# Edge counts: two blocks in one accumulator area, source one-hots on VectorE

### What does this kernel compute?

```python
def _gcn_layer(x, src, dst, norm, W, b, n_nodes):
    h = x @ W
    msg = h[src] * norm[:, None]
    out = jax.ops.segment_sum(msg, dst, num_segments=n_nodes)
    return out + b
...
x = x + _L0_gnn_ref(_layernorm(x, axis=-1), edge_index, ...)      # three such layers, gelu between them
x = x + _L0_ffn_ref(...)
x = x + _L1_gnn_ref(...)
x = x + _L1_ffn_ref(...)
```

### What was edited?

Two blocks (a pair) now share one accumulator area of 25 tiles by 20 destinations. The first block's product fills the area with zeros beyond its 12 keys; the second is accumulated into a window of 12 within the area, at an offset of 0 to 8 that TensorE reads from a table made once. VectorE adds the area of 500 elements to the counts in one instruction. The source one-hots of a pair are made by VectorE in one 16-bit instruction, and GpSimd's are gone. There are four buffers of one-hots, and the additions are placed between one-hots three pairs ahead. TensorE puts one pair into the middle of a dense tile and one behind it.

```diff
-AW = 4 * P + 2 * WIN
+QW = 20
+AW = 4 * P + 2 * QW
+KBUF = 4
...
-        def source_columns(m, t):          # GpSimd
-            if m >= 2:
-                g.wait_ge(quad_mm, 4 * (m - 1))
-            for j in range(4):
-                ins = g.tensor_scalar(src1h[:, m % 2, j, :], iota_w[:, :], srctab[:, t + j:t + j + 1], None,
-                                      ALU.is_equal)
-            ins.then_inc(src_1h, 1)
...
-        def quad(c, k):                    # TensorE
-            m = Q0[c] + k
+        def pair(c, k, p):
+            m = 2 * (Q0[c] + k) + p
+            if p == 0:
+                i = 2 * (QLO[c] + k)
+                _, second[0] = nc.values_load_multi_w_load_instructions(
+                    pair_tab[0:1, i:i + 2], engines=(mybir.EngineType.PE,), min_val=0, max_val=QW - WIN,
+                    skip_runtime_bounds_check_because="clamped to the window when the table is made")
             pe.wait_ge(src_1h, m + 1)
             pe.wait_ge(key_1h, m + 1)
-            for j in range(4):
-                i = 4 * m + j
-                if i >= 2:
-                    pe.wait_ge(added, i - 1)
-                pe.matmul(ps[:, 6 + j % 2, 0:KEYS], src1h[:, m % 2, j, :],
-                          key1h[:, m % 2, j // 2, :, j % 2], start=True, stop=True).then_inc(quad_mm, 1)
+            if m >= 2:
+                pe.wait_ge(added, m - 1)
+            both = ps[:, 6 + m % 2, 0:TILES * QW]
+            pe.matmul(both, src1h[:, m % KBUF, :, 0], key1h[:, m % KBUF, :, :, 0].rearrange("p t w -> p (t w)"),
+                      start=True, stop=False, skip_group_check=True)
+            pe.matmul(both.rearrange("p (t w) -> p t w", w=QW)[:, :, bass.ds(second[0][p], WIN)],
+                      src1h[:, m % KBUF, :, 1], key1h[:, m % KBUF, :, 0:WIN, 1],
+                      start=False, stop=True, skip_group_check=True).then_inc(pair_mm, 1)
...
+                    if between and (q, h) == (1, 0):     # in dense_tile
+                        between()
...
-                    dense_tile(n, i, True)
+                    if 6 <= i < 6 + quads:
+                        dense_tile(n, i, True, lambda: pair(n + 1, i - 6, 0))
+                        pair(n + 1, i - 6, 1)
+                    else:
+                        dense_tile(n, i, True)
                     if i == 3 and n:
                         y_products(n - 1)
-                    if 6 <= i < 6 + quads:
-                        quad(n + 1, i - 6)
...
-        def key_columns(m, t):             # VectorE
-            if m >= 2:
-                v.wait_ge(quad_mm, 4 * (m - 1))
-            v.tensor_tensor(key1h[:, m % 2, :, :, :],
-                            keytab[:, t:t + 4].rearrange("p (a b) -> p a b", b=2).unsqueeze(2)
-                            .to_broadcast([P, 2, KEYS, 2]),
-                            iota_key[:, :, :].unsqueeze(1).to_broadcast([P, 2, KEYS, 2]),
-                            ALU.is_equal).then_inc(key_1h, 1)
-
-        def add_quad(c, m):
-            _, at = nc.values_load_multi_w_load_instructions(
-                off_tab[0:1, 4 * m:4 * m + 4], engines=DVE, min_val=0, max_val=AW - WIN,
-                skip_runtime_bounds_check_because="clamped to the strip when the table is made")
-            for j in range(4):
-                i = 4 * m + j
-                window = counts[c % 2][:, :, bass.ds(at[j], WIN)]
-                v.wait_ge(quad_mm, i + 1)
-                if i:
-                    v.wait_ge(added, i)
-                v.tensor_tensor(window, ps[:, 6 + j % 2, 0:KEYS].rearrange("p (t w) -> p t w", t=TILES), window,
-                                ALU.add).then_inc(added, 1)
+        def key_columns(c, i):
+            m, t = 2 * Q0[c] + i, 4 * QLO[c] + 2 * i
+            if m >= KBUF:
+                v.wait_ge(pair_mm, m - KBUF + 1)
+            v.tensor_tensor(src1h[:, m % KBUF, :, :], srctab[:, t:t + 2].unsqueeze(1).to_broadcast([P, P, 2]),
+                            iota_src[:, :, :], ALU.is_equal).then_inc(src_1h, 1)
+            v.tensor_tensor(key1h[:, m % KBUF, :, 0:WIN, :],
+                            keytab[:, t:t + 2].unsqueeze(1).unsqueeze(1).to_broadcast([P, TILES, WIN, 2]),
+                            iota_key[:, :, :, :], ALU.is_equal).then_inc(key_1h, 1)
+
+        def add_pair(c, i, places):
+            m = 2 * Q0[c] + i
+            window = counts[c % 2][:, :, bass.ds(places[i % 2], QW)]
+            v.wait_ge(pair_mm, m + 1)
+            if m:
+                v.wait_ge(added, m)
+            v.tensor_tensor(window, ps[:, 6 + m % 2, 0:TILES * QW].rearrange("p (t w) -> p t w", t=TILES), window,
+                            ALU.add).then_inc(added, 1)
+
+        def add_strip(c):
+            pairs, places = 2 * QN[c], None
+            for i in range(pairs):
+                if i % 2 == 0:
+                    m = 2 * Q0[c] + i
+                    _, places = nc.values_load_multi_w_load_instructions(
+                        off_tab[0:1, m:m + 2], engines=DVE, min_val=0, max_val=AW - QW,
+                        skip_runtime_bounds_check_because="clamped to the strip when the table is made")
+                add_pair(c, i, places)
+                if i + 3 < pairs:
+                    key_columns(c, i + 3)
...
-            key_columns(0, 4 * QLO[0])
-            for k in range(QN[0]):
-                if k + 1 < QN[0]:
-                    key_columns(k + 1, 4 * (QLO[0] + k + 1))
-                add_quad(0, k)
+            for i in range(3):
+                key_columns(0, i)
+            add_strip(0)
```

More of the change, by code:

```diff
@@ L181, in _build @@
     made = union[:, 3072:7168]
-    src1h = made[:, 0:512].bitcast(BF16).rearrange("p (s j w) -> p s j w", s=2, j=4)
-    key1h = made[:, 512:1712].bitcast(BF16).rearrange("p (s a w b) -> p s a w b", s=2, a=2, b=2)
-    iota_key = made[:, 2912:3212].bitcast(FP16).rearrange("p (w b) -> p w b", b=2)
+    src1h = made[:, 0:512].bitcast(BF16).rearrange("p (s w b) -> p s w b", s=KBUF, b=2)
+    key1h = made[:, 512:2512].bitcast(BF16).rearrange("p (s t w b) -> p s t w b", s=KBUF, t=TILES, b=2)
+    iota_src = made[:, 2512:2640].bitcast(FP16).rearrange("p (w b) -> p w b", b=2)
+    iota_key = made[:, 2912:3212].bitcast(FP16).rearrange("p (t w b) -> p t w b", t=TILES, b=2)
     keytab = made[:, 3212:3420].bitcast(FP16)
     ident_bf = made[:, 3420:3484].bitcast(BF16)
-    srctab = made[:, 3484:3900]
+    srctab = made[:, 3484:3692].bitcast(FP16)
     spread = union[:, 9216:9344]
@@ L201, in _build @@
     gspread = slot0[:, 5224:6056].rearrange("p (k g j) -> p k g j", k=2, j=GE)
+    base_2 = slot1[:, 6144:6560]
     tmpc = hb_tail[:, 0:1248].rearrange("p (k t) -> p k t", k=3)
@@ L235, in _build @@
     held_tab = sb("held_tab", [1, SUBS], I32)
-    off_tab = sb("off_tab", [1, 4 * Q0[STRIPS]], I32)
+    off_tab = sb("off_tab", [1, 2 * Q0[STRIPS]], I32)
+    pair_tab = sb("pair_tab", [1, SUBS // 2], I32)
     gstat = sb("gstat", [P, 2, GE])
@@ L288, in _build @@
         sem(n) for n in ("first_row", "hi_done", "r1_done", "mid_done", "lo_done"))
-    zeroed, src_1h, key_1h, quad_mm, added = (sem(n) for n in ("zeroed", "src_1h", "key_1h", "quad_mm", "added"))
+    zeroed, src_1h, key_1h, pair_mm, added = (sem(n) for n in ("zeroed", "src_1h", "key_1h", "pair_mm", "added"))
     cleared = sem("cleared")
@@ L376, in _ @@
         for c in range(STRIPS):
-            sp.wait_ge(added, 4 * Q0[c + 1])
-            sp.dma_start(counts_out[c], counts[c % 2][:, :, WIN:WIN + CW[c]]).then_inc(stored[c % 2], 16)
+            sp.wait_ge(added, 2 * Q0[c + 1])
+            sp.dma_start(counts_out[c], counts[c % 2][:, :, QW:QW + CW[c]]).then_inc(stored[c % 2], 16)
         sp.wait_ge(stored[0], 16 * 4)
@@ L386, in _ @@
                 sp.wait_ge(s_mm, n - 1)
-                sp.dma_start(counts[n % 2][:, :, WIN:WIN + CW[c]], counts_out[c]).then_inc(loaded[n % 2], 16)
+                sp.dma_start(counts[n % 2][:, :, QW:QW + CW[c]], counts_out[c]).then_inc(loaded[n % 2], 16)
             if n == 2 * STRIPS + 1:
@@ L466, in _ @@
         ins.then_inc(limits_set, 1)
-        g.iota(iota_key[:, :, :], [[1, KEYS], [0, 2]], base=0, channel_multiplier=0,
+        g.iota(iota_key.rearrange("p t w b -> p (t w) b"), [[1, KEYS], [0, 2]], base=0, channel_multiplier=0,
+               allow_small_or_imprecise_dtypes=True).then_inc(tables_made, 1)
+        g.iota(iota_src, [[1, P], [0, 2]], base=0, channel_multiplier=0,
                allow_small_or_imprecise_dtypes=True).then_inc(tables_made, 1)
         g.tensor_copy(ident_bf[:, :], ident[:, :]).then_inc(tables_made, 1)
+        g.memset(made[:, 512:2512], 0.0).then_inc(tables_made, 1)
         def zero(c):
@@ L502, in _ @@
         g.wait_ge(plan_ready, 1)
-        g.wait_ge(tables_made, 2)
         for k in range(TILES):
-            if k < QN[0]:
-                source_columns(k, 4 * (QLO[0] + k))
             less_hi(k, first_rows[:, k, :], h_in[0][:, k, :, :])
@@ L513, in _ @@
         for n in range(2 * STRIPS + 1):
-            c = n + 1
```

(78 more changed lines are left out.)

### What did one profiled run look like?

How to read it: one execution, slowest core, us unless ns; L and a number is a source line. 1 busy time by engine, 2 the same in 40 slices (tenths; PEclk the granted TensorE clock), 3 DMA queues, 4 the chain that set the end, 5 groups by cost and what they waited for, 6 DMA issues and landing times.

```text
span 2563.7 us, 31459 instructions
## 1 busy us (share of the span) xinstructions
PE 2227.0 (87%) x10936; PEld 1622.6 (63%) x10983; DVE 1173.8 (46%) x3135; ACT 459.5 (18%) x652; POOL 947.0 (37%) x1219
## 2 busy tenths in 40 slices
PE   4135777768999999999999999969999999996997
PEld 4102333334644554677777777759999999996776
DVE  6975666664000000133433333346767676762122
ACT  0010110101211100023323233321211111111221
POOL 1299988994101300000000000056666666660200
PEclk9998999999999999999999999979999999997999
DMA  4001111112331232300000001133333333321000
GB/s 104 0 1 52 52 52 52 39 39 72 103 103 39 72 110 62 106 1 1 11 11 1 11 1 40 38 95 104 96 90 97 93 97 92 98 65 34 11 20 20
DMA packets 110245, 139.87 MB, mean 55 GB/s; under 512 B 16113, under 2 KB 95930, under 8 KB 109962
## 3 DMA queue, kind: packets, MB, share of 16 engines
q1 hardware_dynamic: 86842, 79.72, 9.9%
q0 software_dynamic: 19968, 57.96, 8.3%
q10 hardware_dynamic: 3280, 0.21, 0.1%
HBM read 110.69 MB, written 27.16 MB: 54 GB/s over the span
## 4 chain that ended last, share of the span: by engine, by line
PE 80%; DVE 8%; issue 4%; POOL 4%; ACT 2%; DMA 1%; DVEq 1%; SPq 0%; PEld 0%; POOLq 0%; PEldq 0%; ACTq 0%
PE ps L642 23%; PE ps L835 14%; PE ps L852 10%; PE ps L770 7%; PE ps L787 7%; PE ps L810 6%; PE ps L951 3%; PE ps L937 3%; PE ps L662 3%; DVE hbs L1328 2%; PE ps L624 2%; DVE slot L1328 2%; POOL hau L489 2%; POOL hbs L495 1%; PE ps L748 1%
## 5 line engine op out<-in xcount | busy, mean ns | idle before, releaser
L549 POOL DMA_INDIRECT hau<-node_table,idx_src x416 | 395.9, 952 | 991.7 <-issue 870.0
L835 PE MATMUL ps<-hbs,hau 128*128 128x256 f32 x1600 | 407.7, 381 | 0.0
L852 PE MATMUL ps<-hau 128*128 128x192 f32 x1664 | 339.6, 331 | 22.3 <-issue 15.7
L489 POOL TENSOR_SCALAR hau<-iota_w,hau 128x128 bf16<-128x128 f32 x472 | 311.9, 676 | 76.4 <-PE ps L624 44.0
L852 PEld LDWEIGHTS ps<-hau 128*128 128x128 f32 x1664 | 293.8, 192 | 45.9 <-issue 17.0
L835 PEld LDWEIGHTS ps<-hbs,hau 128*128 128x128 f32 x1600 | 295.6, 191 | 22.7
L1514 DVE TENSOR_TENSOR hau<-ps,hau 128x384 f32 x416 | 231.2, 556 | 168.8 <-PE ps L852 156.7
L624 PE MATMUL ps<-hau 128*128 128x300 bf16 x472 | 136.2, 323 | 166.9 <-DVE slot L1328 63.7
L642 PE MATMUL ps<-slot,hau 128*128 128x512 bf16 (+2 forms) x1180 | 238.2, 354 | 3.7 <-DVE slot L1328 2.5
L1469 DVE SCALAR_TENSOR_TENSOR hbs<-ps,rout,hbs 128x256 f32<-128x256 f32 x200 | 88.9, 480 | 324.1 <-PE ps L770 324.1
L624 PEld LDWEIGHTS ps<-hau 128*128 128x128 bf16 x472 | 44.8, 98 | 267.6 <-DVE slot L1328 105.5
(11 more groups left out here) (252 smaller groups left out, 2529.4 us busy)
## 6 DMA issues: line engine op xcount, KB each, us to landing
slot<-counts SPq DMA_DIRECT2D x4, 3200.0 KB, 12.3
hbs<-counts SPq DMA_DIRECT2D x3, 3200.0 KB, 13.1
hau<-node_table,idx_src POOLq DMA_INDIRECT x416, 2.8
counts<-slot SPq DMA_DIRECT2D x2, 3200.0 KB, 11.1
counts<-hbs SPq DMA_DIRECT2D x2, 3200.0 KB, 11.3
hbs<-in_x SPq DMA_DIRECT2D x2, 3072.0 KB
counts<-slot SPq DMA_DIRECT2D x2, 2400.0 KB, 9.6
hbs<-counts SPq DMA_DIRECT2D x2, 2400.0 KB, 10.7
```

The costliest lines, as they stand in the source:

```text
L489: ins = g.tensor_scalar(src1h[:, m % 2, j, :], iota_w[:, :], srctab[:, t + j:t + j + 1], None, ALU.is_equal)
L549: g.indirect_dma_start(out=ring[:, q % SLOTS, t % 4, :], out_offset=None, in_=node_table[:, :], in_offset=bass.IndirectOffsetOnAxis(ap=idx ...
L835: mm = pe.matmul(ps[:, 4 + tile % 2, 0:D], sums[:, h * RELS + r, p0:p0 + P], rw[h][:, r, :], start=(i == 0), stop=(i == HALVES * RELS - 1))
L852: mm = pe.matmul(ps[:, t % 4, h * MW:(h + 1) * MW], ring[:, q % SLOTS, t % 4, h * P:(h + 1) * P], spots[:, t % MBUF, :], start=True, stop= ...
```

### How long did it take before?

| | |
|---|---|
| median of three runs | 2564.28 us (2562.83 to 2565.35) |
| the profiled execution's own time | 2565.37 us |
| its span | 2563.7 us |
| PE busy | 2227.0 us (87%) |
| DVE busy | 1173.8 us (46%) |
| POOL busy | 947.0 us (37%) |
| ACT busy | 459.5 us (18%) |
| mean granted TensorE clock | 0.975 |

### Faster or slower?

Faster: a run takes 4.1% less time than it did.

The changed kernel takes 2460.04 us (median, 2458.81 to 2462.56), beside 2564.82 us of the kernel before in the same comparison: a ratio of 0.9594, 95% interval 0.9577 to 0.961. The profiled execution's span is 2457.1 us.

The account below looks back on a forecast made before the run. Edge counting was to set the pace until about 614 us, through VectorE's period and, in the first strip, GpSimd. Savings of 42 us there and 67 over 100 quads, 109 less 20 for hand-overs and table steps, gave 2475 us (2440 to 2520).

Parts of the forecast that it names:

- a saving of 89 us: Whole kernel: the 109 us from first strip and quads, less 20 us taken off, leading to 2475 us.
- the quads: The 100 groups of four edge blocks behind the first strip: each saves 0.67 us, 67 us together.
- the first strip: First strip of edge counting: runs from 133.81 us over 18 x 2.45 to about 178, 42 us earlier than 220.56.
- The period of 2.45 us: VectorE's edge counting after the change: about 2.45 us for four blocks, where it was 3.12 us.
- an addition's share: VectorE, per pair: one addition of 500 elements, some 0.60 to 0.65 us.
- the key one-hot: VectorE, per pair: the key one-hot halves from 0.77 to about 0.37 us.
- the source one-hot: VectorE, per pair: 256 elements at the rate of the keys, about 0.2 us.
- The allowance of 20 us: Taken off the 109 us for TensorE-VectorE hand-overs with only two accumulators and for the new table steps.
- the waits: VectorE's additions: no longer back to back, so the wait of 0.21 us on each goes.
- The saving of 109 us: Edge counting, before the allowance: 42 us from the first strip plus 67 us from the other 100 quads.
- A way to a slower time: TensorE could stop its products at each register load of the second window's offsets; slower overall was given 0.04.

### Why the kernel got faster, and where the prediction was right or wrong

The prediction of 2475 us (2440 to 2520) was right in direction and held the measured 2460.04 us in its range. Of its steps two missed in opposite directions, and an allowance was hardly needed: it forecast a saving of 89 us, the quads gave 11 more, the first strip 16 less, and of the 20 us taken off almost nothing was used, which makes the 104.7 us found ahead of the end of the counting.

**The main cause.** Behind the first strip VectorE sets the pace of the edge counts, and its period for four edge blocks (a quad) fell from 3.12 to 2.34 us. It had four additions of 300 elements one behind the other, each 0.47 us and held 0.20 us until the addition before it had landed; it now has two of 500 elements, 0.68 us each, with one-hots between them in which the wait runs out. Over the 100 quads behind the first strip that is 78 us of the 104.7. The other 26 us are at the start: there GpSimd, with source one-hots and residuals to make, was the slower engine and had cleared the second strip's counts only at 220.56 us; now they are clear at 172.96 us, and the strip is free to start when VectorE is done with the first, at 194.19 us. Behind the counting next to nothing changed (1947 us to the end, 1949 before).

**That the parts need one another.** With the source one-hots moved to VectorE alone the kernel took 2591.0 us, 25 us more than before: VectorE had 3.43 us for four blocks. With the additions spaced by one-hots as well it took 2521.6 us (2.88 us for four blocks), and with the shared area on top 2460.0. With the shared area and the spacing but the source one-hots on GpSimd it took 2519.3 us, since GpSimd then worked without a pause. GpSimd was close behind VectorE already before the change: from 299.70 to 328.23 us it made source one-hots (2.62 us for a quad) and residuals (0.67) without idle time, 3.24 us for a quad. The windows from 300 to 420 us of these five kernels, before, moved alone, moved and spaced, shared area with GpSimd's one-hots, and after (busy us and instructions of PE, PEld, DVE, ACT, POOL; granted clock; DMA share; GB/s), show the pace-setter change hands:

```profile
300.00:420.00 120.00, 85.09 (x381) 36.51 (x387) 88.20 (x176) 8.73 (x21) 108.96 (x155) 0.99 0.08 28
```
```profile
300.00:420.00 120.00, 79.23 (x347) 33.97 (x353) 89.62 (x189) 6.62 (x17) 25.30 (x18) 0.97 0.08 28
```
```profile
300.00:420.00 120.00, 96.38 (x422) 39.24 (x429) 100.44 (x277) 13.27 (x34) 31.25 (x25) 1.00 0.16 55
```
```profile
300.00:420.00 120.00, 101.59 (x444) 46.16 (x451) 83.14 (x157) 12.84 (x31) 120.00 (x162) 1.00 0.16 56
```
```profile
300.00:420.00 120.00, 113.83 (x508) 52.78 (x516) 96.55 (x242) 14.08 (x35) 38.04 (x27) 1.00 0.22 74
```

In the second line VectorE sets the pace with only 89.62 of 120 us busy, since its own waits between additions, and the start of a turn in which it has little to do, count as idle; in the fourth GpSimd is busy for all of the 120 us. TensorE's work in the stretch rises with the pace, to 113.83 us.

**The period of 2.45 us: right in kind, a little high.** The prediction took about 0.60 to 0.65 us for an addition's share, 0.37 for the key one-hot and 0.2 for the source one-hot; for four blocks these terms add up to 2.34 to 2.44 us, and it wrote 2.45. In the trace they start 0.59, 0.38 and 0.20 us apart, 1.17 us for a pair and 2.34 for four blocks, the low end of its own terms. The 16-bit operations kept the pace of the old ones in the new shapes (600 elements in 0.46 us, where 1200 took 0.77), and the waits went as forecast, since one-hots now stand between the additions. The Trainium skill, page "VectorE: DVE Perf Modes", section "The TRN2 errata — SBUF-src ops pay a fixed extra latency per instruction", gives (N + 151)/0.96 ns for a 32-bit addition of N elements. An estimate by it is 470 ns for 300 elements and 678 for 500; the traces agree, with means of 473 and 678.

**The first strip: missed by 16 us.** The prediction let it run from 133.81 us to 178. It ended at 194. The step that failed was to take VectorE's times as they are beside an idle GpSimd: 18 quads at 2.45 us. GpSimd was free of the source one-hots, and so made all its residuals in one run from 125.9 to 161.2 us, just when VectorE made the first rows (15.55 us in place of 9.69) and the first one-hots (0.93 and 0.79 us in place of 0.46 and 0.28). With most of these residuals left out, the stretch from the first row to the start of the second strip took 51.5 us in place of 69.3. So 17.8 us of it are contention with GpSimd. The new table steps delayed the first rows by 1.9 us (122.98 to 124.87). Against these stand 2 us for the shorter period (18 x 0.11) and 1.5 us for first rows that take 8.17 us when most of GpSimd's subtractions are left out, which leaves the 16.

**The allowance of 20 us: hardly needed.** It was taken off for hand-overs between TensorE and VectorE over two accumulators and for the new table steps. The table steps took 1.9 us. VectorE had no gap in the steady state, and TensorE, a pair ahead of it, lost some 0.15 us ahead of each pair to the wait for an accumulator, so two of them were enough. The saving of 109 us forecast without the allowance was near the 104.7 measured, but that is partly luck, as two misses offset one another: the quads gave 11 us more than forecast (0.78 us each in place of 0.67), the first strip 16 us less.

**A way to a slower time: it did not occur.** TensorE could have stopped its products at each register load of the second window's offsets. The loads are in the trace (count, shortest, median and longest ns, first and last start):

```profile
L617 PEldq TENSOR_LOAD <-pair_tab x118: 529/538/1814, 125.8 to 500.1; - x118
```

Half of them take up to 0.54 us, and the products go on meanwhile: one load starts at 302.2 us, and the first products of the pairs around it start at 300.79, 301.96 and 303.13 us, 1.17 us apart with the load between them and without. The weight loads pause for the same 0.45 to 0.47 us in both cases, until 0.11 us after an addition has freed an accumulator (301.82 to 301.93 us).

### What carries over to other kernels?

An engine with a short busy share can still set the pace, when its operations wait for their own predecessors: look at the period of the repeated group, not at the share. Fill such waits with independent work of the same engine, here the one-hots three pairs ahead, and cut the work itself as well; here the new order, with smaller one-hots, was worth 69 us, halving the additions 62. Where two engines are close to the same limit, one part of a change can lose by itself (moving the one-hots alone cost 25 us) and another give less than half (46 us of 105 with the one-hots left on GpSimd), so try the parts together as well as alone. And an engine that is given less to do may do the rest sooner, at a time when it holds up another: GpSimd's residuals moved into VectorE's first strip and cost it 17.8 us.

### What did the hardware show?

VectorE's operations with two inputs from SBUF and GpSimd's subtractions with two inputs hold one another up: 0.46 to 0.93 us and 0.28 to 0.79 on VectorE, 0.67 to as much as 0.89 on GpSimd where both ran, while VectorE's addition with one input from PSUM kept its 0.67 us, and GpSimd's clearing, which reads nothing, held neither the one-hots nor the additions up. The Trainium skill, page "SBUF — State Buffer", section "Who interferes with whom", states it so: a VectorE instruction with two SBUF inputs contends with a GpSimd instruction that reads SBUF, and not with one that only writes it. The traces agree on each of these.

Operations of VectorE with a single large input from SBUF (the memory that the engines work in) are another matter. With most residuals left out, a cast of 416 columns took 5.68 us from 91.19 us on, beside a clearing of 5.66 us that had started at 90.99; without such a neighbour it took 0.36 us. And the 25 first rows, which are such operations too, took 15.55 us beside GpSimd's subtractions and 8.17 us without most of them.

An addition that waits for the one before it starts 0.67 to 0.68 us after it; an instruction that doesn't wait starts 0.39 us after an addition of 300 elements. The Trainium skill, page "VectorE: DVE Perf Modes", section "The DRAIN you can't avoid", reports that a semaphore after each of a chain of copies costs nothing extra. For these additions, each of which waits for the one before, the measurement differs, and decides: such a wait costs 0.28 us (0.67 less 0.39), which work put between them takes up.
